# A hand-written order around the third feed phase of a four-layer transformer, and turned scores ahead of X's transpose behind the experts

### What is the reference?

```python
for layer in range(4):
    x = x + self_attention(norm(x))         # layer 2: mask from a router on batch 0's keys, and causal; layer 3: causal
    x = x + cross_attention(norm(x), context)
    if layer == 0: x = x + (lin * (gelu * sigmoid(1.702 * gelu))) @ Wff2 + b      # F = 512
    if layer == 1: x = x + sum over the top 2 of 8 experts of gate * expert(h)
    if layer == 2: x = x + relu(h @ w1.T + b1) @ w2.T + b2                        # the third feed phase
    if layer == 3: x = x + gelu(h @ w1 + b1) @ w2 + b2
```

### Which lines change?

Steps 40, 41 and 42 of the loops on GpSimd, VectorE, ScalarE and TensorE are replaced by a `bridge()` that is written out by hand; SyncE's loop stays. In the bridge, the second and third feed products start ahead of the transposes and projections, the transposes and projections of items 43, 44 and 45 come before any scores, the `keep_busy` fillers (matmuls of zeros) sit around the scores of item 43, and the scores of item 44 come last. `fc2` of a plain feed item no longer waits for the next item's turned maxima. Separately, in step 30 (behind the experts), the first two units of `turned_scores` of item 31 are emitted ahead of `turn_x` of item 34, the 12 fillers in front of item 34's projection are dropped, and ScalarE does the two exponentials of those units right after item 34's `turned`.

```diff
+        BRIDGE = next(it.n for it in ITEMS if it.kind == "ffn") + 1
+        BRIDGED = range(BRIDGE, BRIDGE + 3)
...
@@ block.gpsimd
+            def bridge():
+                p, q, r = (item(BRIDGE + k) for k in (3, 4, 5))
+                root(p)
+                root(q)
+                low_parts(p)
+                root(r)
+                low_parts(q)
+                add_row(p)
+                add_row(q)
+                add_row(r)
+                low_parts(r)
...
@@ block.vector
+            def bridge():
+                x, y, z = (item(BRIDGE + k) for k in (-1, 0, 1))
+                p, q, r = (item(BRIDGE + k) for k in (3, 4, 5))
+                finish(x)
+                for k in range(3):
+                    moments(p, k)
+                normalise(p)
+                finish(y)
+                for k in range(3):
+                    moments(q, k)
+                normalise(q)
+                residuals(p)
+                spread_v(p)
+                finish(z)
+                for k in range(3):
+                    moments(r, k)
+                normalise(r)
+                residuals(q)
+                spread_v(q)
+                row_max(p, 0)
+                row_max(p, 1)
+                residuals(r)
+                row_max(p, 2)
+                row_max(p, 3)
+                for k in range(4):
+                    split_maxima(p, k)
+                copy_maxima(p)
+                row_max(q, 0)
+                row_max(q, 1)
...
@@ block.scalar
+            def bridge():
+                x, y, z = (item(BRIDGE + k) for k in range(3))
+                p, q, r = (item(BRIDGE + k) for k in (3, 4, 5))
+                hidden(x, 0)
+                hidden(y, 0)
+                turned(p)
+                first_parts(p)
+                mid_parts(p)
+                turned(q)
+                hidden(z, 0)
+                first_parts(q)
+                mid_parts(q)
+                exps_table()
+                turned(r)
+                first_parts(r)
+                mid_parts(r)
...
-                    for u in range(0 if n else 2, 4):
+                    for u in range(0 if n and not kind_is(item(n - 1), "guide") else 2, 4):
                         exps(cur, u)
...
                 if new:
                     turned(new)
+                if kind_is(cur, "guide"):
+                    exps(nxt, 0)
+                    exps(nxt, 1)
...
-                wait(pe, *all_to("mT_ready", it.n + 1))
+                if it.kind != "ffn":
+                    wait(pe, *all_to("mT_ready", it.n + 1))
...
@@ block.tensor
+            def bridge():
+                x, y, z = (item(BRIDGE + k) for k in range(3))
+                p, q, r = (item(BRIDGE + k) for k in (3, 4, 5))
+                start_ffn(y)
+                fc2(x, 0)
+                turn_x(p)
+                start_ffn(z)
+                project(p)
+                project_v(p)
+                fc2(y, 0)
+                turn_x(q)
+                project(q)
+                project_v(q)
+                fc2(z, 0)
+                turn_x(r)
+                project(r)
+                keep_busy(14, M_BANK, 3 * S)
+                scores(p, 0)
+                keep_busy(12, M_BANK, 3 * S)
+                scores(p, 2)
+                keep_busy(16, M_BANK, 3 * S)
+                turn_maxima(p)
+                scores(q, 0)
...
-                    if n > 0:
+                    if n > 0 and not kind_is(old, "guide"):
                         turned_scores(cur, 0)
                         turned_scores(cur, 1)
...
+                    if kind_is(cur, "guide"):
+
+                        wait(pe, *all_to("hid_done", old.n))
+                        turned_scores(nxt, 0)
                     turn_x(new)
-                    project(new, not (kind_is(cur, "geglu") and kind_is(nxt, "geglu")))
+                    project(new, not (kind_is(cur, "guide") or kind_is(cur, "geglu") and kind_is(nxt, "geglu")))
```

Each engine's loop over the steps begins with the following lines:

```diff
+                if n in BRIDGED:
+                    if n == BRIDGE:
+                        bridge()
+                    continue
```

### What does the profiler show before the change?

One profiled execution on the slowest core, in us unless ns is written; L12 is line 12 of the kernel. 1 busy time (PEld: TensorE's weight loads), 2 busy tenths in 40 slices (PEclk: granted clock), 3 DMA queues, 4 the chain that ended last, 5 costly groups with the idle time before them and its releaser, 6 DMA issues.

```text
span 440.2 us, 15249 instructions; the slowest of 8 cores (434.3 to 440.2 us)
## 1 busy us (share of the span) xinstructions
PE 387.2 (88%) x5940; PEld 317.9 (72%) x5940; DVE 272.7 (62%) x966; ACT 210.4 (48%) x525; POOL 83.6 (19%) x164
## 2 busy tenths in 40 slices
PE   8889999787689999899999999688898877888897
PEld 7667777676566677679999999556677765666686
DVE  6668888545868888862642522678654444886732
ACT  6325554443435564356566556244443432444354
POOL 5322222202212221110000210112121222122110
PEclk9879999989979999999999999899898996999999
DMA  4543444202633445200000110112220021222100
GB/s 100 122 108 86 100 112 123 90 1 48 158 108 81 105 95 144 91 2 1 2 1 7 31 37 8 32 38 45 54 52 3 1 57 35 58 49 63 39 2 25
DMA packets 61634, 25.49 MB, mean 58 GB/s; under 512 B 50555, under 2 KB 57212, under 8 KB 61564
## 3 DMA queue, kind: packets, MB, share of 16 engines
q1 hardware_dynamic: 60732, 24.26, 22.4%
q10 hardware_dynamic: 832, 0.26, 0.3%
HBM read 10.08 MB, written 0.26 MB: 24 GB/s over the span
## 4 chain that ended last, share of the span: by engine, by line
issue 78%; POOL 15%; PE 3%; DMA 1%; DVE 1%; ACT 1%; ACTq 0%; POOLq 0%; SPq 0%; DVEq 0%
POOL RSTD L477 5%; POOL PARTS L488 5%; POOL XB L483 5%; DMA W<-weights 1%; PE OB L1346 1%; POOL GATE L521 1%; PE T L1333 0%; PE A L1196 0%; ACTq L320 0%; PE MB L1145 0%; PE MB L1323 0%; PE S L1246 0%; DVE XN L569 0%; ACT PT L1060 0%; DVE QK L660 0%
## 5 line engine op out<-in xcount | busy, mean ns | idle before, releaser
L618 DVE TENSOR_REDUCE NEGM<-S 128x4 f32<-128x308 f32 (+1 forms) x144 | 80.2, 574 | 10.8 <-PE S L1256 7.1
L477 POOL TENSOR_TENSOR RSTD<-VE,NHALF 128x1 f32<-128x1 f32 x55 | 30.1, 548 | 175.0 <-DVE VE L563 175.0
L1005 ACT ACTIVATE PTC<-T 77x512 f32<-77x512 f32 x72 | 40.6, 592 | 46.3 <-PE T L1276 45.0
L1005 ACT ACTIVATE PT<-T 128x512 f32<-128x512 f32 x72 | 40.2, 596 | 36.6 <-PE T L1291 19.0
L488 POOL TENSOR_TENSOR PARTS<-QK,PARTS 128x256 bf16<-128x256 f32 x36 | 24.1, 669 | 166.8 <-ACT PARTS L1047 166.8
L625 DVE RECIPROCAL REC<-OB 128x128 f32<-128x128 f32 x36 | 34.4, 956 | 31.3 <-PE OB L1313 31.3
L1012 ACT ACTIVATE XT<-A,COL 128x128 f32<-128x128 f32 x53 | 24.4, 461 | 43.8 <-PE A L1172 43.4
L1271 PE MATMUL T<-QKS 64*77 64x128 bf16 (+1 forms) x448 | 41.9, 224 | 2.9 <-ACT PTC L1005 2.0
L1060 ACT ACTIVATE PT<-T,COL 128x128 f32<-128x128 f32 x112 | 32.1, 370 | 21.1 <-PE T L1333 21.1
L1333 PE MATMUL T<-XT,W 128*128 128x128 f32 x304 | 40.2, 277 | 1.7 <-issue 1.3
L1276 PE MATMUL T<-MT,PICK 64*77 64x128 bf16 (+1 forms) x448 | 40.2, 219 | 0.0
(11 more groups left out here) (168 smaller groups left out, 722.1 us busy)
## 6 DMA issues: line engine op xcount, KB each, us to landing
QKS<-PARTS SPq DMA_DIRECT2D x212, 64.0 KB, 2.0
W<-weights SPq DMA_DIRECT2D x31, 256.0 KB, 3.3
X<-x SPq DMA_DIRECT2D x1, 320.0 KB, 3.8
ROW<-rows SPq DMA_DIRECT2D x1, 320.0 KB, 3.8
TILE<-tiles SPq DMA_DIRECT2D x1, 320.0 KB, 2.8
QKS<-PARTS ACTq DMA_DIRECT2D x4, 64.0 KB, 2.1
ROW<-rows SPq DMA_DIRECT2D x1, 256.0 KB, 2.9
out<-X SPq DMA_DIRECT2D x4, 64.0 KB, 1.6
```

Of the source, the lines that this page charges most:

```text
L477: nc.gpsimd.tensor_tensor(RSTD[:, p:p + 1], VE[:, p:p + 1], NHALF[:, :], ALU.pow).then_inc(sem["x_rstd"], 1)
L618: nc.vector.tensor_reduce(NEGM[:, it.n % 2, u % 2, u // 2:HH:2], S_BANK[u % 2][:, 0:4 * it.keys].rearrange("p (h k) -> p h k", h=4), AX.X, ...
L1005: nc.scalar.activation(probs(it)[0:it.keys, 4 * u:4 * u + 4, :].rearrange("p h s -> p (h s)"), T_BANK[u % 2][0:it.keys, :], ACT.Exp, scale ...
```

### What were the times without the change?

| | before |
|---|---|
| time, median of 3 runs | 441.71 us (440.8 to 443.33) |
| profiled execution: time, span of its slowest core | 441.96 us, 440.2 us |
| spans of the eight cores | 434.3 to 440.2 us |
| PE / PEld / DVE | 387.2 (88%) / 317.9 (72%) / 272.7 (62%) us |
| ACT / POOL | 210.4 (48%) / 83.6 (19%) us |
| mean granted TensorE clock of the slowest core | 0.953 |
| stack DMAs (QKS<-PARTS) from SyncE | 212 of 64 KB, median 2.0 us to landing |

### Did it help?

The edit saved 1.8% of the run time.

| | before | after |
|---|---|---|
| time, median | 441.81 us (440.8 to 443.33, 4 runs) | 434.62 us (434.25 to 442.24, 4 runs) |
| profiled execution: time, span of its slowest core | 441.96 us, 440.2 us | 434.49 us, 432.7 us |
| spans of the eight cores | 434.3 to 440.2 us | 426.1 to 432.7 us |

The ratio is 0.9823, with a 95% interval of 0.9801 to 0.9845: the kernel is 1.8% faster. Disturbed runs, as the one of the four after at 442.24 us and two of the ten with the experts' part alone (449.49 and 450.63 us), are in the medians and not in the ratios.

The account below looks back on a forecast made before the run. The prediction took TensorE to be paced by its own order, waiting for a short chain on VectorE, GpSimd and ScalarE while ready work stands behind. 441.7 - 5.4 - 1.8 = 434.5 us, range 431.0 to 438.5.

Parts of the forecast that it names:

- The sum: Whole kernel: 441.7 us less 5.4 us in the third feed phase and 1.8 us behind the experts, 434.5 us.
- The phase's term: Third feed phase: item 43's turned scores come near 366.8 instead of 372.18, 5.4 us won.
- Where the room came from: Ahead of item 43's scores: moved work fits the 12 us of 349 to 361, where TensorE was busy for 8.12.
- The experts' term: Behind the experts: item 31's second pair of turned scores starts near 285.4 instead of 287.38, 1.8 us won.
- From there on the order is the old one and the win is kept: Behind item 43's turned scores: the order stays as before, so the 5.4 us won is kept.
- The rival: Third feed phase onward: TensorE idles, clock near half, stacks late, 7 us given back, 442; within 0.5% 0.07, slower 0.02.

### Why was the prediction right, and which of its steps missed?

The forecast was 434.5 us (431.0 to 438.5), and 434.62 came, a ratio of 0.9823 (0.9801 to 0.9845). The sum came out closer than its terms, and part of that is luck.

- **Main cause, as forecast: the order in the third feed phase.** The forecast said that item 45's transpose and projection, twelve fillers and the last feed product stood between the turned maxima and the turned scores of item 43. That stretch took 7.53 us on the median core before and 0.61 after, and the phase, from its first product to these turned scores, 26.62 and 19.98. With the transpose, the projection and the last feed product alone put back there (the bridge's fillers kept), the stretch took 3.36 us at full clock and the kernel 437.33 us, a ratio of 0.9903 (0.9868 to 0.9937).
- **The low clock was not the cause.** Without the bridge's fillers the granted clock in that stretch was 0.50 on all cores, as low as before (0.50 to 0.55), and the stretch took 1.05 us, the phase 20.09 us and the kernel 435.23 us, a ratio of 0.9827 (0.9792 to 0.9862). With 84 more fillers in the old order the stretch ran at full clock and still took 4.85 us, and the kernel 442.81 us, a ratio of 1.0015 (0.999 to 1.004).
- **What the forecast left out of that stretch.** The three pieces put back cost 2.75 us of the 6.88 that the stretch lost on core 5 (7.49 to 0.61). Another 2.26 us went because item 45's normalised X was there sooner. Before, VectorE took up the feed product that this X rests on only behind item 43's row maxima; the bridge makes that product earlier and has VectorE take it up first. The forecast put all of it down to TensorE's order and named no wait for X. The last 1.87 us are the twelve fillers and the half clock together, which no run separates.
- **The phase's term was too small.** It was put at 5.4 us and measured 6.64 (26.62 to 19.98). The first scores of item 43 and its turned maxima were to slip by 1 us. The scores slipped by 0.50 (13.84 to 14.34 us from the phase's start), and the maxima by about 0.3, as the part between them shrank from 5.22 to 5.03. The turned scores were to follow the turned maxima by 1.1 us and follow by 0.61: the copy of the maxima needed no room of its own, since item 44's scores and the opening matmuls of the turned scores, which don't read it, ran meanwhile.
- **Where the room came from, as forecast.** The moved work went into waits ahead of the scores: in the 12 us ahead of item 43's first scores and a little beyond them, TensorE was busy for 10.38 us (core 5), where it had been for 8.12.
- **The experts' term was right on the median core.** 1.8 us forecast, 1.75 measured (6.45 to 4.70 from item 31's turned maxima to its second turned scores). On core 5, whose rows the forecast read, it was 2.51, since the granted clock there had been 0.76. The wait for X that the turned scores were to fill was not filled whole: 0.47 of 1.14 us are left. And on five of the eight cores the granted clock then stayed at 1.00 on the way to the feed phase, which took 55.5 us and not 57.04; the forecast had nothing for this, and the slowest core did not get it. With the turned scores behind the experts moved, and nothing else, the kernel took 439.75 us, ratio 0.9943 (0.9918 to 0.9969). With the rewritten feed phase alone it took 436.98 us, ratio 0.9884 (0.9836 to 0.9933).
- **"From there on the order is the old one and the win is kept" failed.** From item 43's turned scores to the end it took 68.00 us on the median core before and 68.86 after, and 71.4 on the slowest. Two things show. First, about 0.75 us on the cores at full clock (68.0 before, 68.7 to 69.0 after): item 44's first row maxima used to be taken long before item 43's turned scores, and now fall just behind them, ahead of most of VectorE's work for item 46. On core 5 item 46's transpose came 3.78 us behind those turned scores before (372.18 to 375.96) and comes 4.56 us behind now (360.54 to 365.10), with a wait of 1.05 us for VectorE in front. With item 45's pieces put back behind the maxima, and item 44's row maxima thereby again well ahead of item 43's turned scores, it was 3.78 us once more and the rest took 67.9 us on the cores at full clock. Second, on three of the eight cores, the slowest among them, the granted clock fell some 30 to 40 us behind the phase, and the rest took 71.0 to 71.4 us; before, it had fallen inside the phase, and the rest took 68.0 to 68.7 us on all cores.
- **The rival did not come as told.** It said that the clock would stay near half beyond the bridge and stacks come late, giving back the 7 us. The clock stayed at 1.00 through the phase, and no stack DMA held TensorE on any core from 340 to 400 us. A fall did come later, and took 2.3 to 2.7 us on three cores, of the 9.4 us that the two places had won on the slowest.

So the sum held because misses were opposite: the phase won more than its term, and the rest gave some back. The slowest core after against the slowest before won 2.52 us behind the experts (the granted clock had been 0.76 there), 0.08 on the way to the phase, 6.84 in the phase and 1.42 ahead of them all, where the change does nothing, and gave 3.36 back behind: 7.5 us (440.2 to 432.7). The two places less what was given back are 6.0 us of it; the 1.42 us are a difference between two executions that the change does not explain, so part of the match is luck.

The Trainium skill, "TensorE: Matmul & The Clock Gate", section "What's actually happening", says that the array's clock is gated between 1.2 and 2.4 GHz by how busy the engine has been. The rows agree on the two levels: the granted clock is 1.00 from 360 to 388 us on core 0 and 0.50 from 396 to 400.

### What carries over to other kernels?

Before adding fillers to hold TensorE's clock, look for ready work that stands behind a wait, and for long work that stands between the end of a short chain (here the turned maxima) and what it releases: moving such work into an earlier wait won 6.6 us in a phase of 26.6, while fillers in the old order brought the same phase to full clock on six of eight cores and the kernel won nothing. Look on the other engines too: here the work to be moved also waited for VectorE, whose order had to change with it. Such a move also shifts what runs beside it. Check the first steps behind the rewritten stretch on the engine that is next in line (0.75 us here on VectorE), and compare the stages on all cores and not on the slowest alone.

### What was not expected of the hardware?

**The same stage can be at full clock on one core and at half on another.** Behind the bridge all eight cores run the same instructions, and yet on cores 0, 1 and 3 the granted clock was below 1.00 for some us between 392 and 408 us, and on the other five it stayed at 1.00. Windows of core 0 of the kernel after:

```profile
340.00:360.00 20.00, 16.59 (x190) 13.96 (x182) 10.27 (x32) 8.57 (x27) 5.87 (x11) 1.00 0.21 45
360.00:388.00 28.00, 22.08 (x486) 16.82 (x486) 23.48 (x76) 11.42 (x25) 5.90 (x11) 1.00 0.24 52
388.00:404.00 16.00, 15.31 (x242) 11.22 (x243) 9.45 (x36) 6.75 (x16) 2.60 (x5) 0.79 0.24 52
...
396.00:400.00 4.00, 4.00 (x61) 3.00 (x65) 1.21 (x3) 1.34 (x4) 0.00 (x0) 0.50 0.12 27
```

TensorE's waits ahead of the fall, from 380 to 396 us on core 0 (us in total, times, longest):

```profile
PE A L1250 <- DVE XN L589: 1.0, 1, 1.0
PE MB L1380 <- DVE MPARTS L628: 1.0, 1, 1.0
PE S L1324 <- DVE NEGM L638: 0.5, 2, 0.2
```

And on core 4, whose clock did not fall, in the same steps, 1.54 us earlier as its phase was (378.46 to 394.46 us):

```profile
PE A L1250 <- DVE XN L589: 1.1, 1, 1.1
PE MB L1380 <- DVE MPARTS L628: 1.0, 1, 1.0
PE S L1324 <- DVE NEGM L638: 0.5, 2, 0.2
```

No wait was longer than 1.1 us on either. What tells the two apart isn't in these rows, and it was not tried.

**Behind a stage at full clock the clock can fall where it did not before.** Before, the phase ran at a granted clock of 0.81 to 0.87 and the rest at 0.99 or 1.00. With the bridge alone the phase ran at 1.00 on all cores, and the rest, whose order is the same as with the whole change, at 0.95 to 0.98 and 69.7 to 71.0 us. The old order with more fillers shows the same on some cores: of the six whose phase was at 1.00, three were at 0.95 to 0.98 behind it and three at 1.00. That the one brings the other is not shown, and one kernel speaks against a simple trade: without the bridge's fillers the clock fell in the phase and was also lower behind it, at 0.92 to 0.98 on all eight cores.
